# Three routing instructions of VectorE behind the low parts of k and q, and GpSimd's bias rows three heads later

**Trace summary.** How to read it: one execution, slowest core, us unless ns; L and a number is a source line. 1 busy time by engine, 2 the same in 40 slices (tenths; PEclk the granted TensorE clock), 3 DMA queues, 4 the chain that set the end, 5 groups by cost and what they waited for, 6 DMA issues and landing times. The chain is left out here.

```text
span 978.1 us, 23567 instructions
## 1 busy us (share of the span) xinstructions
PE 890.3 (91%) x6288; PEld 820.3 (84%) x6288; DVE 711.0 (73%) x1846; ACT 655.8 (67%) x1699; POOL 693.3 (71%) x1045
## 2 busy tenths in 40 slices
PE   4899999999998999998989898989898958999985
PEld 3799999888887888897979797989798948899985
DVE  4766677778777878687868777777786638777765
ACT  5788787767776777676768675868686743265643
POOL 3886676867776777677767776777777765777566
PEclk9999999999999999999999999999999979999988
DMA  6666677534352524252524342434363437698792
GB/s 206 143 142 164 156 148 168 111 65 112 64 115 59 120 58 118 58 120 57 119 59 112 65 114 55 113 64 114 66 114 66 96 84 244 210 335 270 202 297 83
DMA packets 255700, 123.79 MB, mean 127 GB/s; under 512 B 213740, under 2 KB 235487, under 8 KB 255584
## 3 DMA queue, kind: packets, MB, share of 16 engines
q1 hardware_dynamic: 244864, 101.18, 44.8%
q0 software_dynamic: 8064, 21.25, 5.9%
q10 hardware_dynamic: 2656, 0.14, 0.2%
HBM read 39.87 MB, written 33.63 MB: 75 GB/s over the span
## 5 line engine op out<-in xcount | busy, mean ns | idle before, releaser
L515 POOL TENSOR_TENSOR pn<-prob,rinv 128x333 f32<-128x333 f32 x256 | 188.1, 758 | 168.6 <-DVE rinv L1075 167.7
L522 POOL TENSOR_TENSOR pl<-pn,ph 128x333 f16<-128x333 f32 x256 | 200.6, 806 | 0.0
L670 ACT ACTIVATE ph<-prob,rinv 128x333 f16<-128x333 f32 x256 | 134.5, 588 | 33.8 <-DVE rinv L1075 33.8
L676 ACT ACTIVATE prob<-ps_s,nmax 128x333 f32<-128x333 f32 x128 | 69.2, 541 | 118.1 <-DVE nmax L878 116.6
L1243 PE MATMUL ps_ar<-pth,v_hi 128*128 128x256 f16 (+1 forms) x384 | 106.6, 278 | 1.2 <-DVE o_lo L1038 1.2
L872 DVE SCALAR_TENSOR_TENSOR v_lo<-ps_g,vscale,v_hi 128x512 f16<-128x512 f32 (+1 forms) x96 | 71.7, 747 | 46.5 <-ACT v_hi L662 45.3
L1243 PE MATMUL ps_ar<-pth,v_lo 128*128 128x256 f16 (+1 forms) x384 | 104.8, 273 | 0.0
L1243 PE MATMUL ps_ar<-ptl,v_hi 128*128 128x256 f16 (+1 forms) x384 | 104.7, 273 | 0.0
L676 ACT ACTIVATE prob<-ps_g,nmax 128x333 f32<-128x333 f32 x128 | 69.0, 539 | 27.8 <-DVE nmax L878 26.7
L1243 PE MATMUL ps_s<-k_hi,q_hi 128*128 128x334 f32 x128 | 51.6, 403 | 37.8 <-DVE q_lo L864 37.3
L1243 PE MATMUL ps_k<-ln_hi,w_hi 128*128 128x334 f32 x256 | 82.3, 321 | 3.0 <-DVE ln_lo L1152 3.0
(11 more groups left out here) (391 smaller groups left out, 3235.8 us busy)
## 6 DMA issues: line engine op xcount, KB each, us to landing
xin<-by_first SPq DMA_DIRECT2D x32, 130.0 KB
xin<-by_second SPq DMA_DIRECT2D x14, 260.0 KB
x_all<-in_x_dram SPq DMA_DIRECT2D x7, 512.0 KB, 3.9
rows_turned<-x2t_hi SPq DMA_DIRECT2D x13, 256.0 KB, 2.4
rows_turned<-x2t_lo SPq DMA_DIRECT2D x13, 256.0 KB, 2.4
w_hi<-rows_turned SPq DMA_DIRECT2D x13, 256.0 KB, 3.1
w_lo<-rows_turned SPq DMA_DIRECT2D x13, 256.0 KB, 4.0
x_all<-by_first SPq DMA_DIRECT2D x12, 260.0 KB, 4.0
```

What stands on the lines that cost most here:

```text
L515: pool.tensor_tensor(pn[:, i, 0:KEYS], prob[:, h % 2, i, 0:KEYS], rinv[:, h % 2, i:i + 1].to_broadcast([P, KEYS]), ALU.mult).then_inc(norm ...
L522: pool.tensor_tensor(pl[:, h % 2, i, 0:KEYS], pn[:, i, 0:KEYS], ph[:, h % 2, i, 0:KEYS], ALU.subtract).then_inc(pl_ready, 1)
L670: act.activation(ph[:, par, i, 0:KEYS], prob[:, par, i, 0:KEYS], ACT.Identity, scale=rinv[:, par, i:i + 1]).then_inc(ph_ready, 1)
L676: act.activation(prob[:, h % 2, i, 0:KEYS], ps_s[i][:, 0:KEYS], ACT.Exp, bias=nmax[:, h % 2, i:i + 1], accum_out=rsum[:, i:i + 1]).then_in ...
```

**Starting point.**

| what | value |
|---|---|
| median of 3 runs | 979.75 us (979.59 to 980.97) |
| the profiled execution | 979.8 us |
| its span, first to last instruction | 978.1 us |
| mean granted clock of TensorE | 0.981 of full speed |
| attention part | about 22 to 805 us of the span |
| TensorE, VectorE, ScalarE, GpSimd busy | 91%, 73%, 67%, 71% |

**Reference program.**

```python
def _L0_xattn_ref(x, latents, ...):
    xn = _layernorm(x, gamma_media, beta_media)
    ln = _layernorm(latents, gamma_lat, beta_lat)
    q = ln @ Wq + bq
    kv = jnp.concatenate([xn, ln], axis=1) @ Wkv + bkv
    ...
    sim = jnp.einsum('bhid,bhjd->bhij', q * DH ** (-0.5), k)
    attn = jax.nn.softmax(sim, axis=-1)
    return einsum('bhij,bhjd->bhid', attn, v) ... @ Wo + bo
...
x = x + jnp.tanh(g_xattn[0]) * _L0_xattn_ref(ctx_1024, _layernorm(x), ...)
x = x + jnp.tanh(g_ffn[0]) * _L0_ffn_ref(_layernorm(x), ...)
```

**Change tried.** GpSimd adds the bias rows in head 7 of a batch and no longer in head 4; in head 7 they stand at the end of the step, behind partners. In head 6 VectorE makes the shifts and the comparison for greater behind k_lo and q_lo of the next head, directly ahead of the comparison for equal. Nothing is added or removed.

```diff
@@ GpSimd, step @@
                 if h == 7 and _live(b - 2, ROUTED):
                     partners(b)
-                if h == 4:
+                if h == 7:
 
                     rows = x_all[:, bass.ds(TT * b, TT), :]
                     pool.wait_ge(z_ready, 3 * (b + 1))
@@ VectorE, step @@
                 if h == 5 and third:
                     next_rows(b)
-                if h == 6 and first:
-                    shifts2(b)
-                if h == 6 and second:
-                    compare_all(b, ALU.is_gt, 0)
                 if h == 7 and second:
                     ranks(b)
                 if _live(s, STEPS):
@@
                 if h == 3 and third:
                     keep_info(b)
+                if h == 6 and first:
+                    shifts2(b)
                 if h == 6 and second:
+                    compare_all(b, ALU.is_gt, 0)
                     compare_all(b, ALU.is_equal, EXP)
                 if h == 7 and second:
                     selected(b)
```

**After the run.** Change in run time: -3.0%.

The changed kernel takes 950.21 us (median of 4 runs, 947.12 to 952.04), the kernel before, beside it, 979.67 (4 runs, 977.9 to 980.97): a ratio of 0.9697, 95% interval 0.9667 to 0.9727. It is faster by 29.5 us, and the forecast was 30.1.

What follows compares the result with a forecast made beforehand. TensorE, busy 91% of the span, was taken as the bound, so only its waits, chiefly head 6's, could be won. 21.4 + 1.8 + 2.5 + 1.3 + 3.1 = 30.1 off 979.8 gives 949.7 us; range 938 to 963.

Steps and rivals of the forecast that it cites:

- Head 6: TensorE's wait of about 3.5 us for q_lo goes entirely in looped batches; the step falls to 5.67 us.
- two-part reason: Head 6's wait: ln_lo stood behind the bias rows; shift waited 2.14 us for rstd, ahead of reciprocals and q_lo.
- ln_lo: VectorE's instruction at the end of head 5: ends 1.25 us earlier, taking about 1.9 us instead of 3.13.
- Head 7: Step gives back part of the gain through the moved shift and comparisons: 7.51 us, 1.37 above 6.14.
- the term called open: How VectorE gets in beside GpSimd: 0.84 us taken per comparison; total 950 or less by the rule, nearer 958 by ln_lo's row.
- Rival 1: Comparisons behind q_lo pass freely at 0.28 us each; gain of 40 us, total 940; chance 0.24.
- rival 2: VectorE misses one or two pn more, 0.74 us each in eleven batches; total 958 to 966; chance 0.21.
- ranks "just fits": In head 7, GpSimd's line 467, which ranks waits for, ends at 547.15; ranks is due at 547.24.
- The rows in GpSimd's pause: Bias rows, 1.31 us, fit GpSimd's 1.98 us idle time at the end of head 7; cost taken as nothing.
- The clock: Two head-7 steps, 7.68 and 7.69 us, ran partly at 1.2 GHz; both taken as gone, 3.1 us.
- Rival 3: VectorE gets the port only when GpSimd goes idle; slower, 991 us; chance 0.03.
- rival 4: The change does not free head 6, q_lo being held by something else as late; 979.8 us; chance 0.02.

Runs made afterwards that it cites:

- the rows alone: Changed kernel with VectorE's shift and first comparison back in their old places, so only the bias rows move to head 7: 961.15 us, 0.9846 of before.
- VectorE's part alone: Changed kernel with the bias rows back in head 4, so only VectorE's shift and first comparison move: 958.15 us, 0.9816 of before.
- the one with one more wait: Changed kernel with one more, long satisfied wait ahead of GpSimd's half of ln_lo; one run: 947.97 us.
- the run with pn next: Changed kernel with GpSimd's half of ln_lo moved behind pl of head 5, so pn follows the indirect DMA; one run: 957.54 us.
- the run with the comparison doubled: Changed kernel with the first comparison made a second time right behind it, into a tile nobody reads: 957.29 us, 0.9803 of before.
- the shift without the comparison: Changed kernel with the first comparison left ahead of the reciprocals, while bias rows and shift move: 963.71 us, 0.9878 of before.

**Why the prediction was right, point by point.**

**Head 6.** q_lo of the next head was forecast 5.54 us behind the first score and came 5.33; TensorE's own work is 5.67, so the step is bound by TensorE. Ten heads 6 gave 35.06, forecast 35.0. The two-part reason holds by both halves: with the rows alone 7.89, with VectorE's part alone 6.61, with both 5.67.

**ln_lo** was forecast at 1.9 and takes 1.88. By the rule of the Trainium skill ("SBUF — State Buffer", "Who interferes with whom"), as the prediction read it, ln_lo should have gone ahead of what GpSimd issued after it. The rows of after (1.88), of the kernel with VectorE's part alone (3.12) and of the one with one more wait (1.86) do not agree; in the run with pn next (1.03) it did go ahead.

**Head 7** was forecast at 7.51 and takes 7.54 to 7.64 in the loop. In batch 10 the shift starts 5.43 behind the first score of head 6, forecast 5.43; the second comparison ends at 8.05, forecast 8.00; the maximum of head 7 starts at 9.62, forecast 9.58; q_lo at 13.16, forecast 13.12. The last 0.08 came from TensorE, which starts 0.14 behind q_lo and not 0.06. The 0.84 for each comparison was the term called open: 0.90 and 0.83 in after. The rule, by which each waits for one pn at most, agrees with these two lengths, but not with the order: the first comparison starts 0.02 ahead of pn and is held all the same. Nor is its price firm: it is 0.28 in the run with VectorE's part alone, where it is issued just as close ahead of pn. That 0.84 came true for the first was therefore in part luck. Rival 1 (both free) and rival 2 (one or two pn more) did not come, and the run with the comparison doubled shows that the path through head 7 passes each 0.8 on in full.

**ranks "just fits"**: it had more room than was said. break_ties ends at 530.44 and ranks starts at 531.39, so 0.95 is left, not 0.09: the 0.84 put in for VectorE's interruptions of GpSimd hardly came, since pn took 1.48 and pl 1.60, 0.09 more than forecast for both.

**The rows in GpSimd's pause** cost nothing in the loop: 0.75 us of the pause is left. In the last batch there is no such pause: GpSimd goes from pl to the rows and then to three weight splits. The prediction let the end hang there on SyncE's loads, which stand behind the transposes of the last pl, and took 1.3 for an earlier GpSimd. That held. GpSimd, SyncE and TensorE of after, end of batch 15:

```profile
764.79 3.70 POOL L562 TENSOR_TENSOR w_lo<-raw,w_hi 128x512 fp32r<-128x512 f32 x3
...
765.07 0.43 SPq L375 DMA_DIRECT2D w_lo<-rows_turned  x1
...
768.08 0.55 PE L1242 MATMUL ps_g<-w_hi 128*128 128x256 f32 x1 [9.23 <-POOL w_lo L562]
```

The same load and the same matmul in the kernel before:

```profile
793.90 0.43 SPq L375 DMA_DIRECT2D w_lo<-rows_turned  x1
...
796.94 0.55 PE L1243 MATMUL ps_g<-w_hi 128*128 128x256 f32 x1 [6.33 <-POOL w_lo L562]
```

The bracket puts this wait of TensorE, ahead of the first gate matmul, down to GpSimd's splits, but the last split ends at 768.49, when the matmul has begun. The program makes this matmul wait for the first two loads as well (`kept_in`), and in all ten traces it starts 0.09 us after the second of them, shown here, has landed. Up to the first score of head 7 batch 15 became 2.97 shorter, and from there to the gate matmul 1.41 longer; the 1.56 left is what the loads come earlier. The rows' move brings it: with VectorE's part alone batch 15 takes 50.37 us up to the gate matmul, as before, with the rows alone 49.27, and with both 48.81.

**The terms of the sum.** Loop batches: 2.14 each forecast, 2.03 measured without the clock's share (9.16 - 5.66 = 3.50 less 1.48), so 20.3 and not 21.4. Batch 3: 2.6 and not 1.8 (8.80 + 6.14 - 12.34), because its head 7 came to 6.71 only. Batch 14: 2.95 and not 2.5, since its head 7 did not grow. Batch 15: 1.56 and not 1.3.

**The clock is the term that was mis-sized**: 3.1 was taken for two stretches at the lower level, and some 1.4 is what it gave (1.54 in batch 3, and in batch 7 1.55 less 1.66). Both stretches are gone, as forecast; head 7 of batch 3 and that of batch 7 had 0.78 and have 1.00. In batches 3 to 13 only three of the ten traces have such stretches, those of the kernel before (two), of the rows alone (four) and of the shift without the comparison (three), the ones whose heads 6 still hold the longest waits. But of the two only the stretch in batch 3 was time won. Three stretches of the kernel before: head 7 of batch 5, head 0 of batch 6, and head 0 of batch 8, which follows the slow head 7 of batch 7:

```profile
297.22:303.36 6.14, 6.14 (x43) 5.71 (x44) 5.50 (x17) 5.08 (x14) 3.65 (x6) 1.00 0.33 65
303.36:311.43 8.07, 7.05 (x50) 5.81 (x47) 4.50 (x11) 4.16 (x11) 3.17 (x6) 1.00 0.27 54
403.99:410.52 6.53, 6.53 (x51) 5.91 (x48) 3.07 (x9) 3.48 (x10) 1.94 (x4) 1.00 0.32 64
```

Batches 6, 8, 10 and 12 begin where the loop returns. At full clock the pair of head 7 and head 0 there takes 6.14 + 8.07 = 14.21; with the slow head 7 it takes 7.69 + 6.53 = 14.22. In the 8.07 TensorE is busy for 7.05 and in the 6.53 throughout: at the return VectorE stands idle and TensorE waits for it, and a TensorE that comes 1.55 later has nothing left to wait for. Five more pairs bear this out, three in the trace of the rows alone and two in that of the shift without the comparison: a head 7 of 7.43 to 7.66 in part at the lower clock, then a head 0 of 6.53 or 6.54, where the other heads 0 at a return take 7.7 to 8.2. VectorE of the kernel after in head 0 of batch 8 (`issue` means that the profile shows nothing that it waited for):

```profile
395.21 0.51 DVE L878 TENSOR_REDUCE nmax<-ps_s 128x1 f32<-128x333 f32 x1 [2.95 <-issue]
```

And the stretch of this head in after, where no low clock precedes it:

```profile
390.44:398.63 8.19, 7.05 (x48) 5.82 (x48) 4.51 (x11) 4.17 (x11) 4.41 (x7) 1.00 0.30 53
```

So in batch 7 the clock gave 1.55 in head 7 and took 1.66 in the head behind it. The prediction stopped at the long stretch; the row behind it, in the same trace, would have given the price.

The time of 949.7 was thus right for its main reason, by terms that were each within about 1 us but for the clock; these errors partly cancel. Rival 3 (VectorE gets in only when GpSimd is idle) would have shown an ln_lo over 4 us, rival 4 a wait in head 6; neither is there.

**What to carry to other kernels.**

When an in-order engine waits in the middle of its path for something that is late, everything that depends on the same late result must leave that place together; moving one of two instructions moved nothing. The place that they move to has its own price: look there at what the other engine that reads SBUF will be doing, and choose the moment in which it idles and your own engine waits anyway (here behind the maxima of head 7: 0.48 in place of 1.65 for the same two comparisons, and another 13.9 us). Where an instruction waits for several things and the profile names one, see whether that one had ended by then: the splits named ahead of the first gate matmul had not, and a load held it.

**What the runs showed of the hardware.**

A comparison issued about 0.02 us ahead of GpSimd's pn is held to 0.90 in the kernel after and passes in 0.28 with VectorE's part alone, batch for batch in the loop. What decides at such a distance is open; a forecast there can be off by 0.6 us a batch either way.

VectorE's ln_lo, issued some 0.4 us into an indirect DMA of GpSimd, stands behind the bias rows and GpSimd's half of ln_lo when these follow (3.12), behind the half alone (1.88), but goes ahead of pn (1.03). Issued 0.2 us into one, in batch 14, it takes 0.50 in all ten traces, whether the bias rows follow or not. The size of GpSimd's next instruction (128x334 or 128x333) or one satisfied wait more does not explain the order; what does was not found.
